# Three expert tiles in native float32 while the attention stage ends

**Profiler page.** The page is one execution under the profiler, slowest core; times in us unless marked ns, Lnnn a source line. Parts: engine busy times, 40 slices in busy tenths (PEclk is TensorE's granted clock), DMA queues, the critical chain, the costliest instruction groups (busy, mean ns, idle before and its releaser), DMA issues.

```text
span 512.5 us, 8821 instructions
## 1 busy us (share of the span) xinstructions
PE 440.0 (86%) x3118; PEld 347.2 (68%) x3118; DVE 393.5 (77%) x704; ACT 306.1 (60%) x471; POOL 183.5 (36%) x193
## 2 busy tenths in 40 slices
PE   4799999898989897761199999999999999999993
PEld 3354545454545453430099999999999999899992
DVE  3846988898988888987468886888778887788950
ACT  3446657374746543310377777788777787777850
POOL 6591333454644545147002401324023142231411
PEclk9979999999999999995589999999999999999997
DMA  6364031303211011112697495875869847597400
GB/s 184 112 210 135 1 104 33 102 30 106 82 43 43 32 52 43 42 43 73 210 341 249 150 305 186 291 246 183 287 188 327 257 159 262 194 334 231 116 22 20
DMA packets 56331, 77.26 MB, mean 151 GB/s; under 512 B 9162, under 2 KB 47179, under 8 KB 56288
## 3 DMA queue, kind: packets, MB, share of 16 engines
q1 hardware_dynamic: 52272, 65.51, 40.1%
q0 software_dynamic: 4016, 11.20, 6.1%
HBM read 65.50 MB, written 11.77 MB: 151 GB/s over the span
## 4 chain that ended last, share of the span: by engine, by line
PE 36%; DVE 7%; ACT 4%; DMA 2%; issue 1%; SPq 0%; POOL 0%; ACTq 0%; POOLq 0%
PE O L1443 14%; PE S L1410 9%; PE T L1410 8%; PE S L1423 4%; DVE w_l L1317 3%; ACT w_h L1266 3%; DVE h_l L1336 2%; DMA w_raw<-W 2%; PE X L1394 1%; DVE xeT_l L1341 1%; ACT h_h L1289 1%; DVE o L1350 1%; POOL out L1249 0%; SPq L287 0%; SPq L288 0%
## 5 line engine op out<-in xcount | busy, mean ns | idle before, releaser
L1249 POOL DMA_INDIRECT out<-o,o_idx x39 | 63.7, 1633 | 200.2 <-DVE o L1350 154.3
L1443 PE MATMUL O<-w_h,h_h 128*128 128x256 f32 x312 | 91.3, 293 | 0.9 <-DVE h_l L1336 0.9
L1443 PE MATMUL O<-w_h,h_l 128*128 128x256 f32 x312 | 88.3, 283 | 0.0
L1443 PE MATMUL O<-w_l,h_h 128*128 128x256 f32 x312 | 88.2, 283 | 0.0
L1443 PEld LDWEIGHTS O<-w_h,h_h 128*128 128x128 f32 x312 | 59.7, 191 | 1.5 <-issue 1.1
L1443 PEld LDWEIGHTS O<-w_l,h_h 128*128 128x128 f32 x312 | 59.7, 191 | 0.3
L1443 PEld LDWEIGHTS O<-w_h,h_l 128*128 128x128 f32 x312 | 59.6, 191 | 0.0
L734 DVE TENSOR_REDUCE smax<-S 128x8 f32<-128x512 f32 x64 | 41.5, 686 | 23.2 <-PE S L1005 23.2
L1322 DVE TENSOR_TENSOR w_l<-w_raw,w_h 128x2048 fp32r<-128x2048 f32 x23 | 52.7, 2290 | 8.4 <-ACT w_h L1271 8.3
L744 DVE RECIPROCAL rden<-den 128x512 f32<-128x512 f32 x16 | 53.6, 3349 | 1.9 <-ACT cn L583 1.2
L1317 DVE TENSOR_TENSOR w_l<-w_raw,w_h 128x2048 fp32r<-128x2048 f32 (+1 forms) x24 | 52.6, 2195 | 0.2 <-ACT w_h L1266 0.2
(11 more groups left out here) (212 smaller groups left out, 1120.9 us busy)
## 6 DMA issues: line engine op xcount, KB each, us to landing
w_raw<-W SPq DMA_DIRECT2D x46, 1024.0 KB, 7.6
g<-bins SPq DMA_DIRECT2D x16, 260.0 KB, 2.7
xt<-x SPq DMA_DIRECT2D x8, 512.0 KB, 3.6
pay<-x SPq DMA_DIRECT2D x8, 512.0 KB, 4.3
bins<-padding POOLq DMA_DIRECT2D x2, 1170.0 KB, 6.1
mi<-mask SPq DMA_DIRECT2D x8, 128.0 KB, 3.7
miT<-maskT SPq DMA_DIRECT2D x8, 128.0 KB, 4.6
g<-bins SPq DMA_DIRECT2D x7, 130.0 KB, 7.5
```

The costliest lines, as they stand in the source:

```text
L1249: pool.indirect_dma_start(out=out_rows, out_offset=bass.IndirectOffsetOnAxis(ap=o_idx[b.h][:, t:t + 1], axis=0), in_=o_sb[b.h][:, t, :], i ...
L1443: mm = pe.matmul(O[t][:, 0:H], hh[b.h][:, f, z], ww[b.h][:, f, :], start=(f == 0 and n == 0), stop=(f == FC - 1 and n == 2))
```

**Timings so far.**

| | before |
|---|---|
| median of three runs | 513.76 us (513.27 to 513.78) |
| profiled execution: own time, span | 514.28 us, 512.5 us |
| PE busy | 440.0 us (86%) |
| DVE busy | 393.5 us (77%) |
| ACT busy | 306.1 us (60%) |
| POOL busy | 183.5 us (36%) |
| weight matrix of 1 MB, from issue to landing | 7.6 us, 46 times |

**Task.**

```python
x = x + tanh(g_xattn[0]) * xattn(_layernorm(x), ctx, ctx, mask, Wq, bq, Wk, bk, Wv, bv, Wo, bo)   # x: 4 x 1024 x 256
x = x + tanh(g_ffn[0]) * ffn(_layernorm(x), Wr, br, W1, W2)                                       # float32 throughout

def ffn(x, Wr, br, W1, W2):                 # 8 experts, W1[e]: 256 x 1024, W2[e]: 1024 x 256
    route = sigmoid(x @ Wr + br)
    max_prob, max_ind = max(route, axis=1), argmax(route, axis=1)
    out = 0
    for e in range(8):
        out = out + (max_ind == e)[:, None] * (gelu(x @ W1[e], approximate=False) @ W2[e])
    return out * max_prob
```

**Change tried.** The counts of the first five of the eight blocks are enough to name three full pairs of 256 rows of one expert each, whatever the distribution. While block 7 is in its first steps, VectorE works out a small table of those three tiles (eleven short operations). Their rows are loaded before block 5 is scattered, their weights into the same raw buffers that the second stage uses. They are computed with the unsplit float32 weights and rows, 16 matmuls of 256 columns for each layer, from three PSUM banks that the first stage has left; no high and low parts are made for them. The first tile's matmuls stand between those of the last two blocks, the second and third behind them; the third tile's rows are normalized behind the full table. Its ScalarE loads Gelu and Exp in turn (five small warming activations). GpSimd adds the residual and stores their rows. The full table leaves these tiles out: 13 pairs and 7 singles remain, and the last tile is now a single. The residual and the ranks are taken together ahead of the row maxima in every block.

```diff
-PAIRS = HALVES - NT
-SINGLES = NT - PAIRS
-NQ = (NT + 2) // 3
-NTP = 3 * NQ
+EARLY, EBLK = 3, 5
+assert EBLK * BLK - E * (TT - 1) > (EARLY - 1) * TT
+TILES = (B * S + E * (TT - 1)) // TT
+SINGLES = 2 * TILES - HALVES
+PAIRS = TILES - SINGLES - EARLY
+NT = PAIRS + SINGLES
+NTP = NT + 1
+EARLY_ON = (EARLY // 2, EARLY - EARLY // 2)
...
 def tile_halves(k):
-    return 1 if k % 3 == 2 and k < 3 * SINGLES else 2
+    return 1 if k % 3 == 2 or k == NT - 1 else 2
+class Early:
+    def __init__(self, e):
+        self.e, self.h, self.m = e, (e + 1) % 2, e // 2
...
+                def early_weights(a, layer):
+                    if a.e >= 2:
+                        before = a.e - 1
+                        if layer == 0:
+                            sp.wait_ge(s["e_l1"], NU * before)
+                        else:
+                            sp.wait_ge(s["e_y_done"], 2 * before)
+                    load_weights(sp, layer, a, e_tab[0:1, 1, a.e:a.e + 1])
+                def early_rows(a):
+                    r = sp.value_load(e_tab[0:1, 0, a.e:a.e + 1], min_val=0, max_val=BINS - TT)
+                    sp.dma_start(g_sb[a.e][:], bins[bass.ds(r, TT), :].rearrange("(n p) c -> p n c", p=P))\
+                      .then_inc(g_in[a.e], 16)
+                sp.wait_ge(s["e_tab_ready"], 1)
+                early_weights(early[0], 0)
+                for h in range(2):
+                    sp.wait_ge(scat[h], 16 + 16 * T * ((EBLK + 1 - h) // 2))
+                for a in early:
+                    early_rows(a)
+                early_weights(early[0], 1)
+                load_rows(LAST)
+                early_weights(early[1], 0)
+                early_weights(early[1], 1)
+                early_weights(early[2], 0)
+                early_weights(early[2], 1)
                 sp.wait_ge(s["tab_ready"], 1)
-                load_weights(sp, 0, Tile(0))
+                for h in range(2):
+                    sp.wait_ge(scat[h], 16 + 16 * T * NBLK // 2)
+                def load_w1(w):
+                    if w.k < 2:
+                        sp.wait_ge(s["e_l1"], NU * (w.k + 2))
+                    else:
+                        sp.wait_ge(s["w1_ready"], w1_count(w) - 2)
+                    load_weights(sp, 0, w, expert_of(w))
+                def load_w2(a):
+                    if a.k < 2:
+                        sp.wait_ge(s["e_y_done"], 2 * (a.k + 2))
+                    else:
+                        sp.wait_ge(s["w2_ready"], a.k - 1)
+                    load_weights(sp, 1, a, expert_of(a))
...
+                    if b.k == EBLK:
+                        for a in early:
+                            pool.wait_ge(g_in[a.e], 16)
...
+                def early_sum(a, t):
+                    pool.wait_ge(s["e_out"], 2 * a.e + t + 1)
+                    pool.tensor_tensor(o_sb[a.h][:, t, :], e_y[:, t, :], g_sb[a.e][:, t, 0:H], ALU.add)\
+                        .then_inc(s["e_sum"], 1)
+                def early_store(a):
+                    pool.wait_ge(s["e_sum"], 2 * a.e + 2)
+                    if a.e:
+                        before = early[a.e - 1]
+                        pool.wait_ge(osc[before.h], 32 * (before.m + 1))
+                    for t in range(2):
+                        pool.indirect_dma_start(
+                            out=out_rows, out_offset=bass.IndirectOffsetOnAxis(ap=e_idx[a.e][:, t:t + 1], axis=0),
+                            in_=o_sb[a.h][:, t, :], in_offset=None, bounds_check=B * S - 1, oob_is_err=False)\
+                            .then_inc(osc[a.h], 16)
+                bias_rows(LAST)
+                norm2_scale(LAST)
+                scatter(LAST_BUT_ONE)
+                early_sum(early[0], 0)
+                early_sum(early[0], 1)
+                scatter(LAST)
+                early_store(early[0])
+                for a in early[1:]:
+                    if a.e >= 2:
+                        pool.wait_ge(osc[a.h], 32 * a.m)
+                    early_sum(a, 0)
+                    early_sum(a, 1)
+                    early_store(a)
...
+                def early_turned(a):
+                    act.wait_ge(s["e_turned"], a.e + 1)
+                    wait(act, s["e_l1"], NU * a.e)
+                    act.copy(e_xT[:], early_bank(a, 0)[:].rearrange("p (c n) -> p c n", c=HC)).then_inc(s["e_xT_ready"], 1)
+                def early_gelu(a, u):
+                    act.wait_ge(s["e_l1"], NU * a.e + u + 1)
+                    wait(act, s["e_y_done"], 2 * a.e)
+                    act.activation(h_f[u][:], early_bank(a, 1 + u)[:], ACT.Gelu).then_inc(s["e_gelu"], 1)
+                def early_out(a, t):
+                    act.wait_ge(s["e_y_done"], 2 * a.e + t + 1)
+                    wait(act, s["e_sum"], 2 * (a.e - 1) + t + 1)
+                    act.activation(e_y[:, t, :], early_bank(a, 5 + t)[:, 0:H], ACT.Copy,
+                                   scale=g_sb[a.e][:, t, C_COEF:C_COEF + 1]).then_inc(s["e_out"], 1)
+                first, second, third = early
+                warm(ACT.Gelu, 0)
+                early_turned(first)
+                early_gelu(first, 0)
+                early_gelu(first, 1)
+                early_gelu(first, 2)
+                warm(ACT.Exp, 1)
+                route_exp(LAST_BUT_ONE)
+                warm(ACT.Gelu, 2)
+                early_gelu(first, 3)
+                x1_copy(LAST)
+                logits_copy(LAST)
+                warm(ACT.Exp, 3)
+                early_out(first, 0)
+                route_exp(LAST)
+                warm(ACT.Gelu, 4)
+                early_out(first, 1)
+                early_turned(second)
+                for u in range(NU):
+                    early_gelu(second, u)
+                early_out(second, 0)
+                early_out(second, 1)
+                early_turned(third)
+                for u in range(NU):
+                    early_gelu(third, u)
...
+                def residual_and_ranks(c, d):
+                    if c is not None:
+                        residual(c, 0)
+                        residual(c, 1)
+                    if d is not None:
+                        sch.begin(d.k)
+                        dve.wait_ge(s["rank_done"], d.k + 1)
+                        sch.add(dve.tensor_tensor(rk[:], rank_bank(d)[:, 0:T * E].rearrange("p (t e) -> p t e", t=T),
+                                                  base[:, 0:E].unsqueeze(1).broadcast_to([P, T, E]), ALU.add))
+                        sch.sync()
+                        sch.add(dve.tensor_tensor(base[:, 0:E], base[:, 0:E], rank_bank(d)[:, T * E:(T + 1) * E], ALU.add))
...
+                    residual_and_ranks(c, d)
+                    table = a is not None and a.k == NBLK - 1
+                    if a is not None:
+                        if table:
+                            early_full()
                         maxes(a, 0)
+                        if table:
+                            early_ends()
                         maxes(a, 1)
+                        if table:
+                            early_places()
                         maxes(a, 2)
+                        if table:
+                            early_table()
...
+                def early_normalize(a):
+                    dve.wait_ge(g_in[a.e], 16)
+                    wait(dve, s["e_turned"], a.e)
+                    g = g_sb[a.e]
+                    dve.tensor_copy(e_idx[a.e][:], g[:, :, C_ID])
+                    for t in range(2):
+                        dve.tensor_scalar(xe[:, t, :], g[:, t, 0:H], g[:, t, C_MEAN:C_MEAN + 1],
+                                          g[:, t, C_RSTD:C_RSTD + 1], ALU.subtract, ALU.mult).then_inc(s["e_xe"], 1)
...
+                early_normalize(early[0])
+                context(LAST, 0)
+                context(LAST, 1)
+                route(None, LAST_BUT_ONE)
+                residual_and_ranks(LAST, LAST_BUT_ONE)
+                norm2_stats_and_slots(LAST, LAST_BUT_ONE)
+                mean2(LAST)
+                early_normalize(early[1])
+                early_taken()
+                route(None, LAST)
+                residual_and_ranks(None, LAST)
+                norm2_stats_and_slots(None, LAST)
...
                 dve.tensor_copy(tab[:], row_f[:]).then_inc(s["tab_ready"], 1)
-                dve.wait_ge(s["tab_ready"], 1)
...
+                def early_turn(a):
+                    bank_released(a, 0)
+                    x = early_bank(a, 0)[:].rearrange("p (c n) -> p c n", c=HC)
+                    for t in range(2):
+                        pe.wait_ge(s["e_xe"], 2 * a.e + t + 1)
+                        for c in range(HC):
+                            mm = pe.transpose(x[:, c, t * P:(t + 1) * P], xe[:, t, c * P:(c + 1) * P], identf[:])
+                    mm.then_inc(s["e_turned"], 1)
+                def early_layer(a, u):
                     if u == 0:
+                        pe.wait_ge(w1_in[a.h], 16 * (a.m + 1))
+                        pe.wait_ge(s["e_xT_ready"], a.e + 1)
```

(217 more changed lines are left out.)

378 lines of the change are left out of this document (145 added, 233 removed).

**Predicted.** TensorE was taken to bound the kernel from 260 us on: 513.8 - 38.4 + 7 = 482.4 us, plus 2 us for waits among the early tiles, gives 484 us, 8 times in 10 between 475 and 494.

**Outcome.**

| | before | changed |
|---|---|---|
| median (four runs each) | 513.51 us (512.17 to 513.78) | 491.85 us (489.19 to 494.24) |
| profiled execution: own time, span | 514.28 us, 512.5 us | 489.19 us, 487.5 us |
| mean granted clock of the profiled execution | 0.957 | 0.985 |
| PE busy | 440.0 us (86%) | 440.7 us (90%) |
| DVE busy | 393.5 us (77%) | 369.5 us (76%) |

What follows compares the result with a forecast made beforehand.

Steps and rivals of the forecast that it cites:

- PE has room there: Around the stage boundary, 220 to 260 us, TensorE works 13.2 of 40 us and idles 26.8 us.
- the 484 us: Forecast time of the whole changed kernel, 8 times in 10 between 475 and 494 us.
- what leaves the second stage: Three pair tiles at some 12.8 us each leave the second stage, 38.4 us off the path setting the end.
- the price of the same tiles in native float32: Early tiles at the boundary: 32 matmuls each at 0.25 us, about 9 us a tile with transposes, 27 us for three.
- what sets the start of the remaining tiles: Full table at about 253 us, third tile waits and runs to about 263, then remaining tiles start; 7 us given back.
- 2 more for waits: Among the early tiles, whose weights follow each other through two buffers: 2 us added.
- the read of the ranks: First stage's end: earlier wait for ranks, with GpSimd's scatter, could stall every engine; end about 515 us, slower 0.03.
- the delay of the router chain: Before the full table: first tile's matmuls and VectorE's normalizing, small table and bookkeeping delay the chain by 4 to 5 us.
- The clock: At 0.50 from 240 to 260 us, it should stay higher with TensorE fed; counted as nothing.
- the surcharge of the early tiles: Time added by early tiles: 7 us from the remaining tiles' later start and 2 us for waits.
- the relief: Second stage without three pair tiles: 38.4 us less on the path that sets the end.

**Why the prediction was right in its direction and range, and where it was wrong.**

**Main cause of the outcome.** Three pair tiles left the stretch that PE bounds, which took 34.8 us off it, and their work went to the end of the first stage, where PE had been idle or at half clock, and put off the start of the remaining tiles by 9.8 us only; moving VectorE's read of a block's ranks out of its PSUM bank ahead of the row maxima, a smaller part of the same change, shortened the first stage as well. From the first layer of the first remaining tile to the end it takes 221.9 us instead of 256.7, and that layer starts at 265.6 us instead of 255.8. With the early tiles and the late read of the ranks the kernel took 495.2 us, with the early read alone 505.7, with both 491.9 (488.3 beside the 495.2), and with neither 513.5 to 514.1. ("Late" is late in the first four blocks; the early tiles need the counts of the fifth.)

**Right: PE has room there.** The prediction said that PE starves for 26.8 of the 40 us from 220 to 260 while VectorE goes through the router chain and the table. In those windows it now works 38.6 us.

**Luck: the 484 us.** The forecast came within 8 us of the median because two errors nearly cancelled: the early tiles delayed the rest by 18.8 us and not by 9, and the earlier read of the ranks, which the forecast had no gain for, gave 9.1 us back ahead of the same point.

**Too large: what leaves the second stage.** The prediction took 12.8 us for a pair, from 308 matmuls in 40 us, a stretch that also holds the first layers of singles, whose matmuls move 512 columns and take 0.24 us each (2.87 us for 12). A pair inserted into the sequence costs 11.94 us, so three are 35.8 us and not 38.4. Of these 34.8 were seen: about 1.0 is gained in tile 0 (from its first layer to its second layer's last 30 matmuls 10.8 us, before 11.8), 2.5 us are lost behind the last store, and 0.5 us is not accounted for. The gain in tile 0 is not shown to be one of the clock: before, its second layer waited for its weight matrix, which landed at 259.8 us, was split, and let PE go on at 264.8 us.

**Wrong: the price of the same tiles in native float32.** The prediction counted 32 matmuls a tile at 0.25 us, from a row that says 2.00 us for x8, and put the three tiles at 27 us. The row's eight entries are four matmuls. A native float32 matmul of 256 columns costs 0.43 us against 0.12 in float32r, a tile 14.5 us, and three 43.5 us: more than the 35.8 us that they relieve PE of later. They pay only because PE would have stood still. By the Trainium skill, "FP8 and Floating Point Precision", section "TensorE Precision Notes", true FP32 takes four passes through the array; the trace is near that, with 3.6 times the time of a float32r matmul (0.43 to 0.12).

**Wrong: what sets the start of the remaining tiles.** The prediction had the full table come late and bind: it is first read at 253 us instead of 248.7, the third tile waits for it, and tile 0 starts at 263. The row of 248.7 us isn't the first read: the table was written at 245.1 us in the kernel before, and the load of tile 0's weights, whose address comes from it, was issued at 246.3 us. In the changed kernel the table was written at 245.0 us, PE didn't wait for the third tile's rows behind it, and PE's own early work set the start. With half of the early tiles' matmuls left out, and the table as early as ever, tile 0 started at 258.1 us and the kernel took 477.7 us, 13.2 us less; only there, with 22.8 us of early work on PE, less even than the prediction's 27, did the third tile wait for its rows behind the table, 2.17 us. Set against the kernel before with nothing but the ranks read earlier, where tile 0 starts at 246.8 us, the early tiles push it back by 18.8 us; the prediction said 7, and 2 more for waits.

**Not foreseen: the read of the ranks.** The prediction named the new place of this read only as a danger to the slower side, a wait that stalls the first stage. It takes a stall away: PE had stood 1.46 us in five of the eight blocks, 7.3 us in all, in front of the matmuls of the values and of their sums, which overwrite the bank of the ranks. With this read moved and nothing else changed, the kernel before took 7.9 us less.

**Too small: the delay of the router chain.** The estimate, for the first tile's matmuls on PE and for VectorE's normalizing, small table and bookkeeping, was 4 to 5 us; it was 8.8, the table being written at 236.2 us with only the ranks read earlier and at 245.0 us with the early tiles too. From the turning of block 7's maxima to the table it takes 52.0 us in place of 45.5, 6.5 us more, and the turning itself comes 2.2 us later, with the small table's operations between the maxima. Of the 6.5 us, 3.0 are VectorE waiting longer for ScalarE's exponentials of the router (4.9 us in three waits, 1.9 without early tiles). That the table was written no later than in the kernel before is the gain of the read, and not a small delay.

**The clock.** The prediction counted a steadier clock as nothing. The half clock from 240 to 260 us is gone; what that was worth no run separates. But the clock isn't nothing: the changed kernel has times from 487.1 us at a mean clock of 0.989 to 494.2 us at 0.970. By the Trainium skill, "TensorE: Matmul & The Clock Gate", Part 1, the array's clock knows a half and a full rate, activity releases the throttle, and the number of matmuls that run at half rate at a kernel's start varies from run to run. The trace agrees as to the levels (0.50 in a window without a matmul, 1.00 in every window from 220 to 260 us of the changed kernel). Between two profiles of the changed kernel the granted clock differs in the first part (0.96 and 0.91 from 20 to 60 us), but far from the start too (0.99 and 0.86 from 200 to 210 us).

**The sum as it came out,** on the profiled spans: 512.5, less 9.1 by the read of the ranks (tile 0 from 255.84 to 246.78 us; the medians give 7.9 for it), plus 18.8 by the early tiles ahead of tile 0, less 34.8 behind it, is 487.4 us; the span is 487.5. The prediction's 484 us was 7.9 below the median: the surcharge of the early tiles was 9.8 too low, the relief 3.6 too high, the ranks gave 9.1 back, and the spread of the clock added 2.7 (491.9 against the profiled 489.2); the rest is rounding and the base, 0.9.

**Left open.** Why the span ends 7.6 us after the last store where it was 5.1 was not tried; the changed kernel has more semaphores and one block of programs in place of two, and whether either matters is not shown. Nor was it settled which stretch of half clock makes the slowest step of 494 us.

**What to carry to other kernels.**

Work brought forward into an engine's idle time may cost more there than where it was, as long as it fits: 43.5 us of native float32 replaced 35.8 us of float32r and still gained some 19 us. But once the gap is full, what is too much moves the end: with 20.7 us of the early matmuls left out, the kernel ended 13.2 us sooner. Before taking a matmul's price from a row with a count, divide by the matmuls in the source, since one source instruction can be two entries. And ask of every operand in a shared bank who is waiting to overwrite it: reading 40 columns of ranks a little earlier was worth 1.5% by itself.

**What the runs showed of the hardware that wasn't expected.**

- A native float32 matmul appears as two entries in the trace (16 of the source as 32); 256 columns took 0.43 us in all, in float32r 0.12.
- The changed kernel has a time that varies by 1.5%, from 487.1 to 494.2 us in twelve runs, in steps that go with the mean granted clock, while the same kernel with the ranks of the first four blocks read late, at a clock of 0.982 each time, gave 495.19 to 495.34 us in four runs. Why the one varies and the other doesn't is not shown. Part of the difference between two profiles of the changed kernel: the windows from 190 to 210 us, with PE 7.2 us busy of the first 10, were granted 0.84 and 0.99 in one execution and 0.80 and 0.86 in another.
- Splitting the weights of a tile costs the same for 128 rows as for 256, so a single takes 7.6 us in the sequence where half a pair is 6.0.
